# Two attentions in one kernel: how projections, denominators and outputs are laid between the score units

### What is the reference?

```python
# attention 0: latents = x of the layer before, x = context; 512 keys
h = jnp.concatenate([x, latents], axis=1)
q = (latents @ q_w + q_b).reshape(b, k_len, NH, DH)
kv = (h @ kv_w + kv_b).reshape(b, p + k_len, NH, DH, 2)
attn = jnp.einsum('bkhd,bnhd->bhkn', q, kv[..., 0]) / DH
attn = softmax(jnp.where(full_mask[:, None, None, :], attn, -jnp.inf))
attn_out = jnp.einsum('bhkn,bnhd->bkhd', attn, kv[..., 1]).reshape(b, k_len, H)
out = rmsnorm(attn_out @ out_w + out_b + residual, postnorm_w)
return jax.nn.gelu(out @ mlp_w1 + mlp_b1) @ mlp_w2 + mlp_b2 + residual
...
# attention 1: 256 keys, from the normalised context
Q = hidden_states @ Wq.T; K = a @ Wk.T; V = a @ Wv.T
attn = softmax(where(mask, Q K^T * scale, -inf))
return hidden_states + jnp.tanh(gate) * ((attn @ V) @ Wo.T)
```

### What was edited?

A table, `fill`, says which products follow each score unit i of each step k. A product is a piece of two to four matmuls: one chunk of q, one source of one chunk of k, half of a v bank, two of the four spread denominators, two of the four head groups of an output chunk. q, and each output, now take a ring bank per chunk and not one for both. k of two pieces, v and o hold their bank from the first piece to the second; `done` numbers the ring's signals, which come with the last piece. q and k are copied, rounded to the high part and reduced to the low part by chunk, each chunk in the step where its readers have ended. In attention 1 both key stacks share one bank and one VectorE instruction, and the maxima's transposition moves from ahead of the first score unit to behind it. In attention 0 the reciprocal of the sums is two instructions of half the columns. Products of probabilities and v come behind the key-major scores of their unit. The core of the diff:

```diff
-                    if MAXIMA_AT[at] < 0 and 2 <= k <= ATT_STEPS + 1:
-                        maxima_to_rows(k - 2)
...
-                    if next_batch(k) is not None:
-                        project_q(b + 1)
-                        for c in range(CH):
-                            project_k(b + 1, c)
...
+        def fill(at, k, i):
+
             b, g = divmod(k, GROUPS)
-            return b if g == 2 and k < ATT_STEPS and b not in early_v(at) else None
-
-        def out_batch(k):
+            inside, old = 0 <= k < ATT_STEPS, b - 2
+            more, own, late = inside and b + 1 < BATCH, inside and b > 0, inside and b not in early_v(at)
             if k == STEPS - 1:
-                return BATCH - 1
-            return (k - 9) // GROUPS if k >= 9 and (k - 9) % GROUPS == 0 else None
-
-        ring = {}
+                return {0: [("den", old, 0)], 1: [("den", old, 1)]}.get(i, [])
+            if at == 0:
+                rows = {(0, 0): (old >= 0, [("sum", old)]), (0, 1): (own, [("k", b, 1, 0)]), (0, 2): (own, [("k", b, 1, 1)]),
+                        (0, 3): (old >= 0, [("den", old, 0), ("den", old, 1)]),
+                        (1, 0): (own, [("q", b, 1)]), (1, 1): (old >= 0, [("o", old, 0, 0)]),
+                        (1, 2): (old >= 0, [("o", old, 0, 1)]), (1, 3): (old >= 0, [("o", old, 1, 0)]),
+                        (2, 0): (old >= 0, [("o", old, 1, 1)]), (2, 1): (more, [("k", b + 1, 0, 0)]),
+                        (2, 2): (more, [("k", b + 1, 0, 1)]), (2, 3): (more, [("q", b + 1, 0)]),
+                        (3, 0): (late, [("v", b, 0, 0)]), (3, 1): (late, [("v", b, 0, 1)]),
+                        (3, 2): (late, [("v", b, 1, 0)]), (3, 3): (late, [("v", b, 1, 1)])}
+                return rows[g, i][1] if rows[g, i][0] else []
+            if i == 0:
+                return []
+            rows = {0: [(old >= 0, ("sum", old)), (own, ("q", b, 1))],
+                    1: [(old >= 0, ("den", old, 0)), (old >= 0, ("den", old, 1)), (more, ("k", b + 1, 0, 0))],
+                    2: [(old >= 0, ("o", old, 0, 0)), (old >= 0, ("o", old, 0, 1)), (more, ("q", b + 1, 0))],
+                    3: [(old >= 0, ("o", old, 1, 0)), (old >= 0, ("o", old, 1, 1)), (more, ("k", b + 1, 1, 0))]}
+            return [piece for due, piece in rows[g] if due]
+
+        def pieces(at, k, i):
+
+            out = []
+            if i == 0 and 2 <= k <= ATT_STEPS + 1:
+                out += [("m", k - 2)]
+            if k < ATT_STEPS:
+                if at == 0:
+                    out += {0: [("ks", k, 0)], 2: [("ks", k, 1), ("qs", k)]}.get(i, [])
+                elif i == 0:
+                    out += [("ks", k, 0), ("qs", k)]
+            return out + fill(at, k, i)
+
...
+            first = [("q", 0, 0), ("q", 0, 1), ("k", 0, 0), ("k", 0, 1)]
+            first += [("v", b, i) for b in early_v(at) for i in range(keys(at) // SEQ)]
+            uses, ends = list(first), list(first)
             for k in range(STEPS):
-                b, g = divmod(k, GROUPS)
-                order, ring_uses = ring_uses, []
-                if late_v(at, k) is not None:
-                    order += [("v", late_v(at, k), 0)]
-                if 2 <= k <= ATT_STEPS + 1:
-                    order += [("m", k - 2)]
-                if at == 0 and out_batch(k) is not None and k < STEPS - 1:
-                    order += [("o", out_batch(k))]
-                if late_v(at, k) is not None:
-                    order += [("v", late_v(at, k), 1)]
-                if den_batch(k) is not None:
-                    order += [("den", den_batch(k), 0), ("den", den_batch(k), 1)]
-                if k < ATT_STEPS:
-                    order += [("ks", k, 0), ("ks", k, 1)]
-                if k < ATT_STEPS:
-                    order += [("qs", k)]
-                if out_batch(k) is not None and (at == 1 or k == STEPS - 1):
-                    order += [("o", out_batch(k))]
-                if next_batch(k) is not None:
-                    order += [("q", b + 1), ("k", b + 1, 0), ("k", b + 1, 1)]
-                if sum_batch(k) is not None:
-                    order += [("sum", sum_batch(k))]
+                for i in range(keys(at) // P):
+                    for piece in pieces(at, k, i):
+                        if len(piece) < 4 or piece[3] == 0:
+                            uses += [piece[:3]]
+                        if last_part(at, piece):
+                            ends += [piece[:3]]
+                after = {STEPS - 2: [("sum", BATCH - 1)], STEPS - 1: [("o", BATCH - 1, 0), ("o", BATCH - 1, 1)]}.get(k, [])
                 if at == 0:
-                    order += {YMS_STEP: [("yms", 0)], YRS_STEP: [("yrs", 0)],
+                    after += {YMS_STEP: [("yms", 0)], YRS_STEP: [("yrs", 0)],
                               STEPS - 1: [("yms", 1), ("yrs", 1)]}.get(k, [])
-                for use in order:
-                    ring[(at, *use)] = len(ring)
+                uses, ends = uses + after, ends + after
+            for use, end in zip(uses, ends):
+                ring[(at, *use)] = len(ring)
+                done[(at, *end)] = len(done)
+
...
+                def project_q(b, c):
                     n0, col = place(b)
-                    bank = use("q", b)
-                    for c in range(CH):
-                        for kt in range(CH):
-                            last = mm(PS[:, bank, c * SEQ:(c + 1) * SEQ], A("q", kt, DIM, c * P, P),
-                                      X[:, n0 + kt, col:col + SEQ], start=kt == 0, stop=kt == CH - 1)
+                    bank = use("q", b, c)
+                    for kt in range(CH):
+                        last = mm(PS[:, bank, 0:SEQ], A("q", kt, DIM, c * P, P), X[:, n0 + kt, col:col + SEQ],
+                                  start=kt == 0, stop=kt == CH - 1)
                     last.then_inc(s.ring_ready, 1)
 
-                def project_k(b, c):
+                def project_k(b, c, i):
+
                     n0, col = place(b)
-                    bank = use("k", b, c)
-                    for i, src in enumerate(srcs):
-                        for kt in range(CH):
-                            last = mm(PS[:, bank, i * SEQ:(i + 1) * SEQ], A("k", kt, DIM, c * P, P),
-                                      src[:, n0 + kt, col:col + SEQ], start=kt == 0, stop=kt == CH - 1)
-                    last.then_inc(s.ring_ready, 1)
-
...
+                    def output(ob, c, h):
+                        if h == 0:
+                            bank = use("o", ob, c)
+                        else:
+                            bank = RING[ring[(at, "o", ob, c)] % len(RING)]
+                        emptied("den", ob, h)
+                        for og in (2 * h, 2 * h + 1):
+                            last = mm(PS[:, bank, 0:SEQ], A("o", og, DIM, c * P, P), On[:, og],
                                       start=og == 0, stop=og == GROUPS - 1)
-                        if c == CH - 1:
+                        if h == 1:
                             last.then_inc(s.ring_ready, 1)
...
+                    piece = dict(m=maxima_to_rows, ks=key_stack, qs=query_stack, sum=sum_denominators,
+                                 den=spread_denominators, o=output, q=project_q, k=project_k, v=project_v)
+                    if 1 <= k <= ATT_STEPS:
+                        for t in range(PAIRS - at):
+                            emptied("ks", k - 1, t)
+                        emptied("qs", k - 1)
+                    for i in range(KT):
+                        query_score(i)
+                        key_score(k - 3, i)
+                        if i in PV_AT[at]:
+                            probs_times_v(k - 4, i - 1)
+                            probs_times_v(k - 4, i)
+                        for name, *which in pieces(at, k, i):
+                            piece[name](*which)
+                        if at == 0 and k == STEPS - 1 and i == 1:
+                            hidden(0, (3,))
...
+                        else:
+                            v.tensor_tensor(kst[:, k % SLOTS, :, 0:SEQ], PS[:, bank, :].rearrange("p (t x) -> p t x", t=PAIRS),
+                                            aug[:, b].unsqueeze(1).to_broadcast([P, PAIRS, SEQ]), ALU.add).then_inc(free, 1)
...
+                    if at == 0 and not last_step:
+                        if has(at, k - 1, "v", b - 1):
+                            keep_v(b - 1, 1)
+                        if has(at, k - 1, "den"):
+                            normalise(old, 0)
+                        maximum(0)
+                        if has(at, k - 1, "den"):
+                            normalise(old, 1)
+                        if k < ATT_STEPS:
+                            key_stack(0)
+                        if has(at, k, "sum"):
+                            invert(old, (0,))
+                        if g == 2 and has(at, k, "o", old, 1):
+                            keep_output(old, 1)
+                        maximum(1)
```

(161 more changed lines are left out.)

227 lines of the change are left out of this document (89 added, 138 removed).

### Where does the old version spend its time?

One profiled execution on the slowest core, in us unless ns is written; L12 is line 12 of the kernel. 1 busy time (PEld: TensorE's weight loads), 2 busy tenths in 40 slices (PEclk: granted clock), 3 DMA queues, 4 the chain that ended last, 5 costly groups with the idle time before them and its releaser, 6 DMA issues.

```text
span 822.2 us, 9813 instructions
## 1 busy us (share of the span) xinstructions
PE 682.9 (83%) x3944; PEld 434.1 (53%) x3944; DVE 488.9 (59%) x657; ACT 318.2 (39%) x447; POOL 215.0 (26%) x239
## 2 busy tenths in 40 slices
PE   4598897788778789889779899788976897789986
PEld 2234445467545446555446675344454676666653
DVE  2526869955665645655623455469699566466452
ACT  2222131243326554444754543321312343565551
POOL 1131844321012121030112351318543210110100
PEclk8799998799958999989999999999988999799998
DMA  9500000000100000000000013000000000000000
GB/s 345 222 0 1 1 0 1 1 2 0 58 1 2 2 1 2 3 0 2 2 1 1 1 52 115 0 1 1 0 1 1 0 1 1 2 3 15 2 15 26
DMA packets 4692, 18.17 MB, mean 22 GB/s; under 512 B 1188, under 2 KB 2726, under 8 KB 3496
## 3 DMA queue, kind: packets, MB, share of 16 engines
q1 hardware_dynamic: 4648, 17.55, 5.7%
HBM read 16.24 MB, written 1.05 MB: 21 GB/s over the span
## 4 chain that ended last, share of the span: by engine, by line
PE 59%; DVE 30%; ACT 5%; issue 4%; DMA 1%; POOL 0%; DVEq 0%; SPq 0%; POOLq 0%; ACTq 0%
DVE mx L1251 5%; PE PS L596 5%; PE PS L451 5%; PE PS L801 5%; PE PS L452 4%; PE PS L814 4%; DVE PS L1068 4%; PE PS L784 3%; PE PS L759 3%; ACT probs L1508 2%; PE PS L834 2%; PE PS L513 2%; PE PS L709 2%; PE PS L700 2%; PE PS L719 2%
## 5 line engine op out<-in xcount | busy, mean ns | idle before, releaser
L1251 DVE TENSOR_REDUCE mx<-PS 128x2 f32<-128x1024 f32 (+1 forms) x96 | 117.1, 1220 | 73.0 <-PE PS L759 48.9
L1508 ACT ACTIVATE probs<-PS 128x1024 f32<-128x1024 f32 x96 | 98.3, 1024 | 34.3 <-PE PS L784 32.8
L1692 POOL CAST mxs<-mx 128x8 fp32r<-128x8 f32 x32 | 6.1, 191 | 264.6 <-DVE mx L1251 264.6
L784 PE MATMUL PS<-qst,kst 64*128 64x256 f32 x384 | 48.4, 331 | 17.7 <-ACT probs L1508 17.1
L784 PEld LDWEIGHTS PS<-qst,kst 64*128 64x128 f32 x384 | 32.3, 198 | 43.2 <-issue 24.9
L801 PE MATMUL PS<-probs,vp 128*32 128x256 f32 x768 | 53.4, 398 | 1.1 <-ACT probs L1508 1.1
L1626 POOL TENSOR_TENSOR xm<-xm,xaP 128x1024 f32<-128x1024 f32 x20 | 45.2, 2272 | 31.1 <-DVE xm L1038 31.1
L570 PE MATMUL PS<-vhi,sel 128*128 128x512 f32 x64 | 37.9, 592 | 17.4 <-DVE sq L1083 5.1
L759 PE MATMUL PS<-kst,qst 64*128 64x512 f32 x128 | 34.8, 536 | 20.3 <-DVE mx L1251 18.6
L1068 DVE TENSOR_TENSOR PS<-PS,kS 128x512 f32<-128x512 f32 x64 | 43.5, 686 | 8.9 <-PE PS L573 8.8
L1540 ACT ACTIVATE qst<-PS,con 128x512 fp32r<-128x512 f32 x32 | 22.0, 688 | 53.0 <-PE PS L853 52.0
(11 more groups left out here) (209 smaller groups left out, 1549.0 us busy)
## 6 DMA issues: line engine op xcount, KB each, us to landing
wa<-in_wa SPq DMA_DIRECT2D x1, 3328.0 KB, 23.7
wr<-in_w SPq DMA_DIRECT2D x3, 1024.0 KB, 4.9
xm<-in_sel SPq DMA_DIRECT2D x1, 1536.0 KB, 10.5
wr<-in_w SPq DMA_DIRECT2D x1, 1280.0 KB, 13.2
wa<-in_wa SPq DMA_DIRECT2D x1, 1280.0 KB, 7.7
wr<-in_w SPq DMA_DIRECT2D x1, 1152.0 KB, 5.4
X<-in_x SPq DMA_DIRECT2D x2, 512.0 KB, 5.3
C<-in_ctx SPq DMA_DIRECT2D x1, 1024.0 KB, 16.7
```

Of the source, the lines that this page charges most:

```text
L784: last = mm(PS[:, e, i * SEQ:(i + 1) * SEQ], kst[rows, G % SLOTS, t, kt * P:(kt + 1) * P], qst[rows, G % SLOTS, t, :], start=True, stop=True)
L1251: v.tensor_reduce(out, got, AX_X, ALU.max).then_inc(s.max_ready, 1)
L1508: a(probs[:, G % 2, kk, t].rearrange("p e i q -> p e (i q)"), PS[:, 0:2, :], ACT.Exp)\
```

### How long did it take before?

| what | before |
|---|---|
| median of three runs | 826.07 us (822.74 to 826.79) |
| profiled execution: its time, its span | 824.02 us, 822.2 us |
| TensorE busy, of the span | 682.9 us, 83% |
| VectorE busy | 488.9 us, 59% |
| ScalarE busy | 318.2 us, 39% |
| GpSimd busy | 215.0 us, 26% |
| TensorE on the chain that ended last | 59% |
| VectorE on the same chain | 30% |
| mean granted TensorE clock | 0.933 |

### Did it help?

The kernel now needs 6.5% less time.

The change takes the kernel from 825.6 us to 771.66 us (medians of four runs each, 769.07 to 774.69 after): ratio 0.9353, 95% interval 0.931 to 0.9395. That is 54 us, where 20 us had been forecast. The profiled execution took 771.07 us, its span is 769.1 us.

The account below looks back on a forecast made before the run. TensorE was taken to set the pace in both attention loops, but with stops and starts. Terms 13 + 6 + 2 + 1 - 2 = 20 us off 826 us gave 806 us, range 793 to 818 us.

Parts of the forecast that it names:

- TensorE waits in the score loop of attention 0: Attention 0's score loop: TensorE waits 18.6 us for maxima and 12.7 us for exponentials, which the change could win.
- The gain in attention 0, put at 13 us: Attention 0: products laid between score units fill TensorE's waits, winning under half of 31.3 us, 13 us.
- the two listed waits: Attention 0: TensorE's waits for the maxima, 18.6 us, and for the exponentials, 12.7 us, 31.3 us in all.
- Attention 1, put at 9 us: Attention 1: 6 us from later transposed maxima, 2 us from the new-batch stall, 1 us from the reciprocals.
- The later transposition: Attention 1: transposing maxima behind the first score unit mostly removes the 9.1 us wait for GpSimd, about 6 us.
- The stall at a new batch: Attention 1: converting k and q by chunk a batch ahead removes the stall at each new batch, about 2 us.
- The wait for the reciprocals: Attention 1: TensorE's 2.7 us wait for the reciprocals should shrink by 1 us.
- The charge of 2 us for ring banks and shorter instructions: Both attentions: more uses of three ring banks, shorter ordered ScalarE and VectorE instructions, and longer-held banks cost 2 us.
- The prediction's way to a slower kernel: Pieces wait for ring banks in nearly every step, 1 us lost in each of 32; 832 us or more; slower 0.09.
- Dealing out as the carrier of the gain: Attention 0: the same products, laid half a bank at a time between score units, run during TensorE's waits, 13 us.

### Why was the prediction wrong?

**The main cause.** Each attention runs as a loop of score units: TensorE writes a unit's scores to one pair of banks, VectorE takes their maximum (1.22 us), and only then can TensorE write the next. The change takes out most of what delayed a unit beyond that, by three rearrangements of the same matmuls: the projections, denominators and outputs, called fills here, are dealt out between the units; the scores that ScalarE exponentiates are issued ahead of the products of probabilities and v; and the key stacks of attention 0 are made in two places of a step and not one. TensorE's idle time in attention 0 fell from 30.9 to 11.0 us and in attention 1 from 13.8 to 2.2 us, and its busy time by 15.1 and 8.5 us. Taken back one after another from the changed kernel, the rearrangements cost:

| undone, one on top of the other | ratio to before | us, of 825.6 | attention 0 | attention 1 |
|---|---|---|---|---|
| nothing (the changed kernel) | 0.9353 | | 146.8 us | 78.0 us |
| fill products back in blocks | 0.9568 | 17.8 | 155.4 | 88.0 |
| and scores behind the products of probabilities and v, attention 1's transposition first | 0.9747 | 14.8 | 172.7 | 94.1 |
| and attention 0's key stacks in one place | 0.9884 | 11.3 | 176.3 | 94.1 |
| and the rest of the change (the kernel before) | 1 | 9.6 | 181.9 | 98.1 |

Each ratio is uncertain by 0.3 to 0.5%, and each step from one to the next by some 4 to 6 us; with another order of undoing the shares change. The dealing out is about a third of the 54 us; that it is larger than the order inside a step with attention 1's transposition is not settled. In attention 0 by itself the order is the largest part, 17.3 of 35.1 us, and the dealing out is 8.6 us. The 11.3 us of the third step stand against 3.6 us in attention 0 and 4.1 us between the two profiled executions, so that step may well be smaller than its ratio says. The last step was not split further: it holds attention 1's merged stack, the conversion by chunk, the halves of the reciprocal and a bank for each output chunk, and also two changes of order that come with the new loops: attention 0's maxima are transposed behind unit 0 and not inside unit 1, and ScalarE copies the products of probabilities and v after its last exponential.

**TensorE waits in the score loop of attention 0: right.** The prediction listed TensorE's waits for the maxima and the exponentials as what could be won there. They went from 16.7 and 11.8 us to 6.7 and 1.8 us between the first and the last step with scores (18.6 and 12.7 us had been read over a slightly longer stretch).

**The gain in attention 0, put at 13 us: this step failed, it was 35.1 us.** Three terms were too small or missing.
- Only the two listed waits, 31.3 us, were counted, and under half of them as reachable, since only steps with a fill to lay in were to win. TensorE was idle 30.9 us in the stage before and 11.0 us after: 19.9 us, two thirds, were reached. The order inside a unit takes away the wait for the exponential in every step, also in those with nothing to lay in.
- The swap of the scores for ScalarE and the products of probabilities and v was in the diff and had no term for attention 0. With the fills in blocks it is the only edit in attention 0 between steps without fills of 7.5 and 9.0 us, and between 155.4 and 172.7 us of that stage.
- Busy time was taken as fixed. It fell by 15.1 us for the same matmuls; some 8 us of that by the clock, an estimate, which was at 0.50 from 230 to 250 us before and at 0.79 and 0.83 after. The rest was not split; a part is in the scores for ScalarE, whose matmuls took 334 ns on average before, some of them right behind a wait, and 281 ns after, 5.4 us in all with their share of the clock.

**The split of the stacks was not priced, and it works only with the new order.** Steps of attention 0 without fills, by kernel:

| | stacks in one place | stacks split |
|---|---|---|
| products of probabilities and v first | 9.3 us (kernel before), 9.0 (changed kernel taken back that far) | 9.0 us |
| scores first | 8.6 to 9.9 us (in the kernel before) | 7.8 us (in the kernel before), 7.5 (in the changed kernel) |

Before, one unit of such a step was 3.51 us long where the others are 1.8 to 2.0 us: the wait for the exponential, both stacks and their four VectorE additions followed each other in it. With the split alone the delay is only moved, to two units of 2.5 and 2.7 us, and with the order alone TensorE's wait for the exponentials went from 11.8 to 0.2 us over the stage and its wait for the maxima from 16.7 up to 23.9 us. Both together bring every unit near the pace of its maximum. There a fill is nearly free: in the changed kernel a step with one piece of q in it takes 7.9 us, though the piece alone is 1 us of matmuls.

**Attention 1, put at 9 us: right in kind, too small; it was 20.1 us.** The later transposition was given 6 us and measured 4.9 us, some 4 us uncertain, when it alone was put back (776.6 us for 771.7 us). The stall at a new batch was given 2 us; with q and k back in one block attention 1 is 6.2 us longer. The wait for the reciprocals, given 1 us, is no longer among TensorE's waits there. The order inside a unit gave 2.6 us, and no term had it. A clock of 1.00 instead of 0.95 came on top.

**The charge of 2 us for ring banks and shorter instructions: small, as charged.** The three banks that all other products share cost TensorE two waits of 1.8 us in all in attention 0, for the normalisation to free one, and one of 0.3 us; before, such waits were 1.2 us. VectorE's and ScalarE's busy times changed by 1.1 and 3.3 us downward. The prediction's way to a slower kernel, 832 us by such a wait in nearly every step, did not occur.

**Dealing out as the carrier of the gain: wrong as the whole story.** The prediction gave 13 of its 20 us to it. With every fill in a block again attention 0 still takes 155.4 us: 181.9 - 155.4 = 26.5 of its 35.1 us do not need the dealing out.

### What carries over to other kernels?

In a loop where two engines pass one bank back and forth, price the loop unit by unit: write down the start of each link's instruction in a step that carries nothing else, and whichever unit is longer than the others names what stands between the link and its next use. Expect more than one thing to stand there: removing one of two delays in a unit can leave the step as it was (9.0 us with the stacks together or split, in the old order). Issue first what another engine waits for and put independent products behind it; spread not only large blocks but also the small work of the engine on the chain. And do not take a matmul engine's busy time as a floor while its granted clock in that stage is under 1; but do not count on the clock either. With all rearrangements the clock of attention 0 rose from 0.90 to 0.95, with the order alone it stayed at 0.90, and with order and split in the kernel before it was 0.87, each with fewer waits than before.

### What was not expected of the hardware?

- A gain in one stage was paid back in the next at a lower clock: with scores ahead of products in the kernel before, attention 0 was 10.8 us shorter and the stretch behind it 7.0 us longer, with TensorE busy 258.0 us for 249.9 us on the same 1283 matmuls, at a granted clock of 0.93 for 0.96. In the changed kernel this stretch is 4.7 us longer, at 0.94. What in those stretches sets the clock was not isolated.
- Busy time in a window does not tell its clock: in attention 1's first steps of the kernel before, TensorE was busy 5.63, 7.94 and 7.88 us of 10 from 690 to 720 us, at a clock of 0.93, 0.56 and 1.00, while attention 1 of the changed kernel holds 1.00 throughout.
- The low level may cost a step less than its matmuls suggest. The 6.46 us of matmuls in the window of 230 to 240 us at 0.50 would, as an estimate, take half as long at the full level; but between two maxima VectorE waited 0.77 to 0.98 us for the scores there and 0.59 to 0.76 us from 266 to 278 us, at 1.00, a few tenths of a us at most in each unit. The first steps also hold less work, so this was not isolated.
